# Attention passes reordered: the last query chunk of all four head groups behind the other chunks

## The edit

Attention's units are no longer 4 x 40. There are 16 passes of a group and a chunk: first, group by group, the passes of chunks 0, 1 and 2 (24 units for a group, units 0 to 95), then the passes of the last chunk for all four groups (units 96 to 159). All four groups' keys stay on chip in `kk`, the values of all groups in `v_sb`, and a pass's queries go into one of four slots `qq`; the turned rounds have two slots (`qT`). The rotated queries of the last chunk wait in `wk_d`. The steps of chunks 0, 1 and 2 stand between units 78 and 148, those of chunk 3 between the shared expert's blocks. The loops over groups on ScalarE and VectorE are unrolled, the weight splitting has two buffers instead of three and other places, and GpSimd sends the rows of chunks 0 to 2 during attention. All four high parts that ScalarE makes for VectorE are those of chunk 3.

```diff
-UNITS = [(j, kt) for j in range(NC) for kt in range(TPC * (j + 1))]
+CAUSAL = NC - 1
+PASSES = [(g, c) for g in range(NKV) for c in range(CAUSAL)] + [(g, CAUSAL) for g in range(NKV)]
+NPASS = len(PASSES)
+UNITS = [(p, kt) for p, (g, c) in enumerate(PASSES) for kt in range(TPC * (c + 1))]
...
-NRAW, NSPLIT = 3, 3
+NRAW, NSPLIT = 2, 2
...
-NEXT_ROUNDS = {26 + 2 * r: [("round", 1, r)] for r in range(ROUNDS)}
-FIRST_GROUP = {
-    4: [("round", 0, 2)], 8: [("out", 0, 0)], 12: [("out", 0, 1)], 14: [("round", 0, 3)],
-    24: [("out", 0, 2)], **{30 + 2 * r: [("round", 1, r)] for r in range(ROUNDS)}, NU - 1: [("weights",)],
-}
-MID_GROUP = {1: [("out", 1, 3)], 4: [("out", 0, 0)], 12: [("out", 0, 1)], 24: [("out", 0, 2)], **NEXT_ROUNDS}
-LAST_GROUP = {
-    0: [("out", 1, 3)], 4: [("out", 0, 0)], 5: [("step", 0, 0)], 6: [("step", 1, 0)], 8: [("step", 2, 0)],
...
+SCHEDULE = {
+    4: [("round", 2)], 8: [("out", 0)], 12: [("out", 1)], 18: [("round", 3)], 20: [("round", 4)], 24: [("out", 2)],
+    27: [("round", 5)], 28: [("out", 3)], 30: [("weights",)],
+    36: [("out", 4)], 39: [("round", 6)], 41: [("round", 7)], 43: [("round", 8)],
+    48: [("out", 5)], 52: [("out", 6)], 60: [("out", 7)], 63: [("round", 9)], 65: [("round", 10)], 67: [("round", 11)],
+    72: [("out", 8)], 76: [("out", 9)],
+    78: [("step", 0, 0)], 80: [("step", 1, 0)], 82: [("step", 2, 0)], 83: [("step", 3, 0)], 84: [("out", 10)],
+    85: [("round", 12)], 90: [("step", 4, 0)], 91: [("step", 5, 0)], 92: [("step", 6, 0)], 94: [("round", 13)],
+    96: [("out", 11)], 99: [("step", 7, 0)],
+    101: [("step", 0, 1)], 103: [("step", 1, 1)], 105: [("step", 2, 1)], 106: [("step", 3, 1)], 107: [("round", 14)],
+    109: [("round", 15)], 112: [("out", 12)], 114: [("step", 4, 1)], 115: [("step", 5, 1)], 117: [("step", 6, 1)],
+    123: [("step", 7, 1)],
+    125: [("step", 0, 2)], 127: [("step", 1, 2)], 128: [("out", 13)], 130: [("step", 2, 2)], 131: [("step", 3, 2)],
+    138: [("step", 4, 2)], 139: [("step", 5, 2)], 141: [("step", 6, 2)], 144: [("out", 14)], 148: [("step", 7, 2)],
 }
 STEPS = 8
 AFTER = {
-    (2, 0): [("out", 0, 3), ("step", 4, 2)], (2, 1): [("step", 5, 2)], (2, 2): [("step", 6, 2), ("step", 0, 3)],
-    (3, 0): [("step", 1, 3)], (3, 2): [("step", 2, 3), ("step", 3, 3)], (4, 0): [("step", 7, 2)],
-    (5, 1): [("step", 4, 3), ("step", 5, 3)], (5, 2): [("step", 6, 3)], (6, 2): [("step", 7, 3)],
+    (0, 0): [("out", 15)], (0, 1): [("step", 0, 3), ("step", 1, 3)], (1, 1): [("step", 2, 3), ("step", 3, 3)],
+    (3, 1): [("step", 4, 3), ("step", 5, 3)], (3, 2): [("step", 6, 3)], (4, 2): [("step", 7, 3)],
 }
...
-SPLIT_AT = {(1, 3): 3, (1, 11): 4, (1, 23): 3, (2, 11): 5, (2, 23): 4}
+SPLIT_AT = {35: 5, 51: 3, 59: 5, 75: 3, 83: 4}
...
+            squares_qk(2, 0, NT)
+            output(4)
+            scale_qk(2, 0, NT)
+            rotate(2, 0, NT)
+            for p in range(6, 9):
+                take_round(p)
+            output(5)
+            squares_qk(3, 0, NT)
+            output(6)
+            scale_qk(3, 0, NT)
+            output(7)
+            rotate(3, 0, NT)
+            for p in range(9, 12):
+                take_round(p)
+            output(8)
...
+            def turn_round(p):
+
+                g, c = PASSES[p]
+                pe.wait_ge(rot_ready, min(c + 1, 3) if g == 0 else 3 + g)
+                next_use("round", p)
                 for t in range(TPC):
-                    ins = nc.tensor.transpose(ps[0:QKD, X_BANK, t * P:(t + 1) * P],
-                                              wk_b[:, TPC * c + t, :, :].rearrange("p h d -> p (h d)"), ident[:])
+                    rows = wk_d[:, g, t] if c == CAUSAL else wk_b[:, TPC * c + t]
+                    ins = nc.tensor.transpose(ps[0:QKD, X_BANK, t * P:(t + 1) * P], rows.rearrange("p h d -> p (h d)"),
+                                              ident[:])
                 ins.then_inc(x_full, 1)
...
+            for u in range(LAG):
+                scores(u)
+            turn_round(1)
+            for q in range(NU):
+                u = q + LAG
+                if u < NU and not TPC <= u < TPC + LAG:
+                    scores(u)
+                times_values(q)
+                exchange(SCHEDULE.get(q, ()))
+                if q == TPC - 1:
+                    for u in range(TPC, TPC + LAG):
+                        scores(u)
```

More of the change, by code:

```diff
@@ L53 @@
 LAG = 2
[L54 removed]
+CAUSAL = NC - 1
+PASSES = [(g, c) for g in range(NKV) for c in range(CAUSAL)] + [(g, CAUSAL) for g in range(NKV)]
+NPASS = len(PASSES)
+UNITS = [(p, kt) for p, (g, c) in enumerate(PASSES) for kt in range(TPC * (c + 1))]
 NU = len(UNITS)
[L56 to L57 removed]
+LAST_OF = [max(u for u, (q, _) in enumerate(UNITS) if q == p) for p in range(NPASS)]
+PER_G = sum(TPC * (c + 1) for c in range(CAUSAL))
+TAIL_U = NKV * PER_G
 QKD = (HS + 1) * HD
@@ L60 @@
 Q_PARTS, K_PARTS = (HI, LO, HI), (HI, HI, LO)
-MOVES = 2 * len(Q_PARTS) + len(K_PARTS)
 K_BY_ACT = 2
-PIECES = [("shared", k) for k in range(KD)] + [("shared down",)]
+NQ = 4
+PIECES = [("shared", k) for k in range(KD)] + [("shared down", 0, SH - 1), ("shared down", SH - 1, SH)]
 PIECES += [("up", w, k, half) for w in range(2) for k in range(KD) for half in range(2)]
 PIECES += [("down", h, pair) for h in range(2) for pair in range(E // 2)]
-PIECE_COLS = 3 * D
-NRAW, NSPLIT = 3, 3
+PIECE_COLS = 4 * F
@@ L90, with place_of, moves_of, moved @@
 AFTER = {
-    (2, 0): [("out", 0, 3), ("step", 4, 2)], (2, 1): [("step", 5, 2)], (2, 2): [("step", 6, 2), ("step", 0, 3)],
-    (3, 0): [("step", 1, 3)], (3, 2): [("step", 2, 3), ("step", 3, 3)], (4, 0): [("step", 7, 2)],
-    (5, 1): [("step", 4, 3), ("step", 5, 3)], (5, 2): [("step", 6, 3)], (6, 2): [("step", 7, 3)],
-}
[L97 to L120, removed]
-SPLIT_AT = {(1, 3): 3, (1, 11): 4, (1, 23): 3, (2, 11): 5, (2, 23): 4}
+    (0, 0): [("out", 15)], (0, 1): [("step", 0, 3), ("step", 1, 3)], (1, 1): [("step", 2, 3), ("step", 3, 3)],
+    (3, 1): [("step", 4, 3), ("step", 5, 3)], (3, 2): [("step", 6, 3)], (4, 2): [("step", 7, 3)],
+}
+BEFORE = [("round", 0), ("round", 1)]
+ORDER = BEFORE + [v for u in sorted(SCHEDULE) for v in SCHEDULE[u]] + [v for u in sorted(AFTER) for v in AFTER[u]]
+X_ATTN = len(BEFORE) + sum(len(v) for v in SCHEDULE.values())
+def place_of(*item):
+    return ORDER.index(item) + 1
+def moves_of(p):
+    return 2 * len(Q_PARTS) + 2 + (0 if p < K_BY_ACT else len(K_PARTS))
+def moved(p):
+    return 16 * sum(moves_of(q) for q in range(p % NQ, p + 1, NQ))
+SPLIT_AT = {35: 5, 51: 3, 59: 5, 75: 3, 83: 4}
 PADS_BY_ACT = 4
 FLAT_FIRST = (NC - 1) * SH
[L126 to L129, removed]
+LOW_ON_POOL = (0, 1, 2, 3)
+LOW_ON_DVE = tuple(n for n in range(FLAT) if n not in LOW_ON_POOL)
+HIGH_ON_ACT = (("step", 0, 3), ("step", 1, 3), ("step", 4, 3), ("step", 5, 3))
 def shared_rows(m):
@@ L191, in build @@
         y_sb = sb("y_sb", [P, NT, D], F32)
-        v_sb = sb("v_sb", [P, NT, VW], F32)
+        x_sb = y_sb
         o_sb = sb("o_sb", [P, CH], F32)
+        shT = sb("shT", [P, 2, P], F32R)
         rec = sb("rec", [P, TPC, HPG], F32)
[L197 to L223, removed]
+        prep = ExitStack()
+        qkv = sb("qkv", [P, NT, QKV], F32, prep)
+        prep.close()
+        steps_mem = ExitStack()
+        yT_hi = sb("yT_hi", [P, KD, CH], F32R, steps_mem)
+        yT_lo = sb("yT_lo", [P, KD, CH], F32R, steps_mem)
+        res = sb("res", [P, TPC, D], F32, steps_mem)
+        xs = sb("xs", [P, 2, TPC, ROW], F32, steps_mem)
+        cmp_ = sb("cmp_", [P, 2, TPC, E, E], F32, steps_mem)
+        steps_mem.close()
         moe = ExitStack()
@@ L231, in build @@
         moe.close()
[L232 to L244, removed]
@@ L272, in build @@
         over_w13.close()
-        w13 = sb("w13", [P, 2, KD, E, UP], F32R)
-        ws = sb("ws", [P, 2, KD, 2, FS], F32R)
-        ws2 = sb("ws2", [P, 2, SH, D], F32R)
+        qT = sb("qT", [P, 2, 2, CH], F32R)
+        first = ExitStack()
+        tern = sb("tern", [P, 2, 3, D], BF16, first)
+        wload = sb("wload", [P, 2, 3, D], F32, first)
+        wb_proj = sb("wb_proj", [P, 2 * D], BF16, first)
+        part1 = sb("part1", [P, QKV * D // P], BF16, first)
+        part2 = sb("part2", [P, QKV * D // P + QKV * D // P // GROUP], BF16, first)
+        wqT = sb("wqT", [P, KD, QKV], F32R, first)
+        first.close()
+        raw = sb("raw", [P, NRAW, PIECE_COLS], F32)
+        parts = sb("parts", [P, NSPLIT, 2, PIECE_COLS], F32R)
+        cos_sb = sb("cos_sb", [P, NT, HD], F32)
+        sin_sb = sb("sin_sb", [P, NT, HD], F32)
+        gain = sb("gain", [P, NH], F32)
+        shift = sb("shift", [P, NH], F32)
+        small_w = sb("small_w", [P, 3, NH], F32)
+        shift_rows = sb("shift_rows", [P, NH, HD], F32)
+        pads = sb("pads", [P, 1, ROW], F32)
+        pad_ids = sb("pad_ids", [P, PADS, 1], I32)
+        kk = [sb(f"kk{g}", [P, T], F32R) for g in range(2)]
+        shared_mem = ExitStack()
+        ws = sb("ws", [P, 2, KD, 2, FS], F32R, shared_mem)
```

(210 more changed lines are left out.)

536 lines of the change are left out of this document (226 added, 310 removed).

## The program it belongs to

```python
x = x + attn(layernorm(x));  x = x + ffn(layernorm(x))

def attn(x):
    q, k, v = split(ternary_linear(x, w_qkv))         # 16 heads of 16; 4 key/value heads
    q, k = rotary(rms_norm(q)) * q_gain, rotary(rms_norm(k))
    attn = softmax(where(causal, q @ k.T * scale, -inf))
    return ternary_linear(rms_norm(attn @ v), w_proj)

def ffn(x):
    top_vals, top_idx = top_k(sigmoid(x @ w_router), 2)       # weights normalised to sum 1
    out = sum(combine[:, e] * ((silu(x @ w1[e]) * (x @ w3[e])) @ w2[e]) for e in range(8))
    return out + (silu(x @ ws1) * (x @ ws3)) @ ws2
```

## The kernel as it stood

| | us |
|---|---|
| time, median of 3 runs | 519.78 |
| lowest and highest of them | 519.34, 521.77 |
| span of the profiled execution | 525.6 |
| TensorE (PE) busy | 461.9 |
| ScalarE (ACT) busy | 352.7, of it exponentials 259.2 |
| VectorE (DVE) busy | 312.2 |
| GpSimd (POOL) busy | 185.6 |

### Profiler output for the unedited kernel

The page is one execution under the profiler, slowest core; times in us unless marked ns, Lnnn a source line. Parts: engine busy times, 40 slices in busy tenths (PEclk is TensorE's granted clock), DMA queues, the critical chain, the costliest instruction groups (busy, mean ns, idle before and its releaser), DMA issues.

```text
span 525.6 us, 9844 instructions
## 1 busy us (share of the span) xinstructions
PE 461.9 (88%) x3202; PEld 261.0 (50%) x3202; DVE 312.2 (59%) x859; ACT 352.7 (67%) x548; POOL 185.6 (35%) x243
## 2 busy tenths in 40 slices
PE   1496999999999999999999997997797899999981
PEld 1484333233323333333334442466685799998871
DVE  6977336733395313743157676587976466666646
ACT  3246889998998989989987775754151355555520
POOL 3632012016678033671212034017065044444410
PEclk9969799999999999999999998999798799999996
DMA  7131105443892539623359703056125333444268
GB/s 205 32 80 46 27 19 162 119 98 102 198 341 65 116 93 304 199 78 82 100 152 360 297 22 101 2 125 178 39 82 161 82 111 113 124 128 124 82 217 293
DMA packets 61243, 69.09 MB, mean 131 GB/s; under 512 B 12259, under 2 KB 53443, under 8 KB 60579
## 3 DMA queue, kind: packets, MB, share of 16 engines
q1 hardware_dynamic: 57371, 58.21, 39.0%
q0 software_dynamic: 3408, 9.34, 5.0%
q10 hardware_dynamic: 416, 0.92, 0.7%
HBM read 32.68 MB, written 26.22 MB: 112 GB/s over the span
## 4 chain that ended last, share of the span: by engine, by line
PE 57%; DVE 15%; ACT 10%; issue 7%; DMA 3%; POOL 2%; SPq 2%; another core or an unknown queue 1%; ACTq 0%; DVEq 0%; POOLq 0%
PE ps L1640 17%; PE ps L1620 11%; ACT prob L823 10%; PE ps L1824 8%; PE ps L1843 4%; PE ps L1766 3%; PE ps L1676 2%; PE ps L1560 2%; PE ps L1847 2%; PE ps L1815 2%; PE ps L1833 2%; PE ps L1581 2%; DVE y_sb L1503 1%; DVE stats L1222 1%; PE ps L1649 1%
## 5 line engine op out<-in xcount | busy, mean ns | idle before, releaser
L823 ACT ACTIVATE prob<-ps 128x1024 f32<-128x1024 f32 (+3 forms) x320 | 259.2, 921 | 37.5 <-PE ps L1620 31.5
L1640 PE MATMUL ps<-prob,v_sb 128*32 128x512 f32 (+3 forms) x1280 | 151.7, 547 | 2.0 <-POOL prob L664 2.0
L1620 PE MATMUL ps<-qk 64*128 64x512 f32 (+3 forms) x640 | 118.8, 433 | 15.0 <-ACT prob L823 11.1
L664 POOL TENSOR_SCALAR_AFFINE_SELECT prob<-prob 128x512 f32<-128x512 f32 x64 | 46.5, 731 | 182.1 <-ACT prob L823 182.0
L1620 PEld LDWEIGHTS ps<-qk 64*128 64x128 f32 x640 | 52.7, 186 | 110.0 <-ACT prob L823 92.6
L759 POOL DMA_INDIRECT pair_out<-yo,xg x39 | 37.4, 959 | 59.0 <-DVE yo L1483 58.7
L1640 PEld LDWEIGHTS ps<-prob,v_sb 128*32 128x32 f32 x1280 | 25.3, 108 | 46.1 <-issue 32.1
L717 POOL DMA_INDIRECT rows_by_expert<-xs,slots x32 | 31.4, 981 | 26.4 <-ACT xs L838 9.2
L1134 DVE COPY o_sb<-ps 128x512 f32<-128x512 f32 x16 | 11.1, 691 | 47.7 <-PE ps L1640 47.7
L1766 PE MATMUL ps<-x2T,ws 128*128 128x512 f32 (+1 forms) x144 | 36.4, 402 | 0.0
L1824 PE MATMUL ps<-w,xt_hi 128*128 x156 | 33.0, 334 | 0.0
(11 more groups left out here) (199 smaller groups left out, 695.5 us busy)
## 6 DMA issues: line engine op xcount, KB each, us to landing
qk<-qT SPq DMA_DIRECT2D x138, 64.0 KB, 2.1
w_parts<-parts SPq DMA_DIRECT2D x16, 352.0 KB
w<-w_parts SPq DMA_DIRECT2D x2, 2816.0 KB, 14.4
xg<-rows_by_expert SPq DMA_DIRECT2D x39, 129.0 KB
yfin<-pair_out SPq DMA_DIRECT2D x8, 512.0 KB, 8.1
raw<-in_w SPq DMA_DIRECT2D x8, 352.0 KB
w_parts_d<-parts SPq DMA_DIRECT2D x16, 176.0 KB
w_parts<-w_parts_d SPq DMA_DIRECT2D x1, 2816.0 KB
```

The costliest lines, as they stand in the source:

```text
L664: nc.gpsimd.affine_select(out=t, in_=t, compare_op=ALU.is_ge, fill=0.0, base=0, pattern=[[0, HPG], [1, P]], channel_multiplier=-1).then_in ...
L823: nc.scalar.activation(prob[:, u % NPB, 2 * hf:2 * hf + 2, c0:CH], ps[:, b:b + 2, c0:CH], ACT.Exp, scale=SCALE).then_inc(exp_done, 1)
L1620: ins = M(ps[:, 2 * (n % NSB) + h, c0:CH], qk[rows, par, PAIRS, kt * P:(kt + 1) * P], qk[rows, par, hf, j * CH + c0:(j + 1) * CH], start=T ...
L1640: ins = M(ps[VW * h:VW * (h + 1), O_BANK, c0:CH], v_sb[:, kt, :], prob[:, u % NPB, h, c0:CH], start=(kt == 0), stop=(u == LAST_OF[j]), ski ...
```

## Expected

ScalarE's exponentials and TensorE's matmuls were taken to share the limit around the change. Steps -4, late rotation +8 and the stretch behind attention -10 summed to -6 us, so 514 us, range 504 to 526.

## Timing with the edit

Change in run time: +11.4%.

| | before | after |
|---|---|---|
| time, median (lowest to highest), us | 520.29 (519.34 to 521.77) | 580.30 (577.16 to 585.88) |
| ratio to before | | 1.114, 95% interval 1.108 to 1.119 |
| span of the profiled execution, us | 525.6 | 575.4 |
| mean granted TensorE clock | 0.955 | 0.905 |

The ratio leaves out the slowest run of after (585.88 us), which was in a slower state of the chip.

A forecast was written before the change was run, and what follows sets the result against it.

The forecast's parts named there:

- the expert tiles start sooner after attention: Between attention and expert tiles: one chunk of steps left, about 3 us less TensorE work, 7 us less idle: -10 us.
- the rotation: VectorE's scaling and rotation late for TensorE: ScalarE loses about 6 us at the third group, 1 to 2 at the second.
- the way to the other side: Rotations stall every group 8 to 10 us, splitting late for masks, steps still 14 us: about 529 us; slower 0.17.
- the cost of the steps: Projection and routing steps within attention: 24 over the last 64 units cost 10 us, instead of 14 for 20 over 40.

## Afterwards

### Why the prediction was wrong

**The main cause.** The kernel became 60 us slower (520.3 to 580.3 us) because in the reordered attention two kinds of input are due soon after the work that makes them. TensorE waits for masks in groups 2, 3 and 4, and in groups 2 and 3 also for the rotated queries and keys of the next group; the 24 units of each of these groups took 58 to 61 us instead of 41. One kind is late by the weight traffic: loads of raw expert weights and stores of split ones share SyncE's one queue, in order, with the moves of queries and keys. A load stands behind a move that is not yet due, GpSimd's split waits for the load, and the masks that TensorE needs stand behind the split on GpSimd. With this traffic taken away from beside the moves and every split kept, the kernel took 553.1 us, 27 us less, and TensorE's wait for masks there fell from 19.0 to 0.4 us. The other is VectorE's norm, scaling and rotation of the third and fourth group, which end after TensorE has reached the round that turns their result. With these left out the kernel took 562.9 us in a single run, 17 us less. With both taken away it took 531.4 us, again in a single run: 49 of the 60 us.

**Half right: the expert tiles start sooner after attention.** Some 10 us were expected from leaving one chunk of steps behind attention instead of one and a half: 3 us of TensorE's work and 7 of its idle time. The stretch fell by 5.4 us, from 65.8 to 60.4: TensorE's busy time there by 3.9 us, as expected, its idle time only from 12.0 to 10.5.

**Right in kind, too small: the rotation.** The prediction saw that the third group's scaling and rotation (13 us before) would start at unit 36 and be wanted at unit 39. It priced this at 6 us, and the next such place at 1 to 2 us, 8 us in all. The trace has TensorE idle for 7.5 and 5.0 us at the two places, and a TensorE that has idled runs its next matmuls slower (eight products with the values behind a wait took 1.93 us instead of 1.06). Leaving the rotation out gained 17 us with the weight traffic in place and 22 us without it (553.1 to 531.4). The estimate subtracted the units that ScalarE still had in flight, but added nothing for the clock; how much of the difference the clock is was not told apart. Nearly half of the 12.5 us of waiting, an estimate of 6 us, is VectorE running slower than in the second group, while GpSimd splits weights beside it: scaling and rotation took 11.5 us for the third group against 9.6 for the second, and the rotation alone 9.0 us for the fourth against 5.1.

**The step that failed: nothing was charged for the weight traffic.** It appeared only in the way to the other side, as bursts of splitting late for the masks, in a sum of 529 us. That sum does not follow from its parts either: three groups held up by 8 to 10 us each, less the 10 us to be gained behind attention, give 534 to 540 us. The runs put 27 us in place of the nothing. The profile before had no such wait, since there a round's queries and keys were due twelve units later or more, and TensorE's waits for masks were 1.4 us in two whole groups. The prediction carried this over to a schedule in which scores are due seven units after the round that makes their queries and keys, the weight pieces have two buffers instead of three, and five pieces in one burst need loads that stand behind the next move in the program. Reading SyncE's program against the schedule would have shown it: the load of the fifth piece of the first burst stands behind the move of the round at unit 39, and so can't be issued before that round is turned.

Order, buffers and traffic were told apart. With the loads put ahead of the moves the kernel took 565.3 us; with three buffers as before, 571.1 us. With the loads ahead of the moves and the rotation left out it still took 559.6 us, since now the moves stood behind unfinished splits and the scores waited 12.1 us for keys. So neither of the two orders of that one queue which were tried meets both deadlines; only the run without the traffic did.

**Wrong in sign: the cost of the steps.** Spreading 24 steps over the last chunk's units was to cost 10 us instead of the 14 that 20 steps cost in the last group before. The 14 were misread: the prediction took the product that ends at 343.4 us for the last of attention, but 24 more follow, to 346.8, so the steps cost 17.1 us there, and 19.7 when the four rounds are counted that an undisturbed group holds and the last one doesn't. After, the units of the last chunk take some 20 us more than before's without rounds on either side, and group 4, in whose units seven of the 24 steps stand, keeps about 6 us over its neighbour when all else is in time (48.7 against 42.6 us). That is some 26 us against 20: more, not less. The matmuls of the steps alone kept TensorE busy for 21.8 us before and for 25.1 us in the run with both causes taken away. TensorE was busy for 96% of an undisturbed group (66.85 of 69.5 us), so there was little room to hide steps in, however they were spread. No run left the steps out; this is read from the traces.

**What stays open.** With both causes taken away the kernel is still 11 us above before. In the traces of these two it is 4 us, as the profiled execution of before was some 7 us longer than its median run: attention ends 9.4 us later (356.2 against 346.8), and the stretch behind it is 5.4 us shorter. Of the 9.4 us the first group has 4.9 (96.9 against 92.0), groups 2 and 3 have 3.3, no more than the rounds that they now hold, and the rest is the cost of the steps. Why the first group is later was not tried; TensorE waits 5.0 us there for moved queries and keys, against 2.0 before, and in the other traces of the changed kernel and its variants the group ends anywhere from 95.7 to 99.3 us. Nor was it tried whether the two causes can be removed while the whole computation is kept, or how much the rotation gains with the splits elsewhere.

### What to carry to other kernels

Before units are reordered, write down for each engine's and queue's program what stands ahead of each item, and for each item when it can start and when it is due; an order that was harmless with a group's worth of slack may close a chain (load behind move, split behind load, mask behind split) once the slack is a few units. A queue that serves two consumers with different deadlines can delay one or the other in either order, as the wait that moved from masks to keys shows. Work that is spread over the units of an engine with hardly any idle time is to be charged in full, as the steps were here. And a wait of TensorE should be charged with more than its length, for the matmuls behind it ran at a lower clock here.

### What the runs showed of the hardware

Issuing was not small beside the transfer. One DMA of a move took about 0.6 us in SyncE's queue (four in 2.41 us), so the eleven of a move hold it for 6 to 7 us, against a median of 2.1 us from issue to landing for one. The Trainium skill, "DMA: Bandwidth & Descriptors", section "Issuing engines are not separate DMA queues", says that the time a sequencer takes to initiate a DMA is usually small relative to the DMA; here it is over a quarter of it, and over the eleven of a move it adds up: the measurement decides.

The granted clock fell from 1.00 to 0.84 to 0.88 in stretches where TensorE idled for 5 to 7.5 us at a time, and returned to 0.96 to 1.00 when the idle times were gone. The Trainium skill, "TensorE: Matmul & The Clock Gate", section "Part 1: The HAM clock gate", says that an idle TensorE falls to 1.2 GHz and a busy one runs at 2.4 GHz; the trace agrees: eight matmuls of one kind took 1.93 us right behind a wait and 1.06 us ahead of the waits.

VectorE's rotation was slower beside GpSimd's split. In the run without weight traffic one addition of 128x384 elements took 0.55 us with GpSimd idle, and 2.02 us a group later. VectorE's timeline of that run, and GpSimd's:

```profile
136.55 0.55 DVE L1102 TENSOR_TENSOR wk_b<-wk_a,wk_c 128x384 f32<-128x384 f32 x1
...
182.59 2.02 DVE L1102 TENSOR_TENSOR wk_b<-wk_a,wk_c 128x384 f32<-128x384 f32 x1
```

```profile
174.59 1.69 POOL L701 TENSOR_TENSOR parts<-raw,parts 128x704 fp32r<-128x704 f32 x1
...
181.93 2.26 POOL L701 TENSOR_TENSOR parts<-raw,parts 128x704 fp32r<-128x704 f32 x1
```

The slow addition lies beside a split that itself took 2.26 us instead of 1.69. In the changed kernel the same addition also took 2.02 us beside a split of 2.26 us. The Trainium skill, "SBUF — State Buffer", section "SBUF: two separate sides", says that VectorE with two inputs from SBUF and GpSimd take turns at one port for a whole instruction; these durations agree. A run with the splits elsewhere, which would show how much of the late rotation comes from this, was not made.
